# A vision block in one launch: TensorE's instructions for a batch's query tiles written out in a row, and an own tile for the local pass's probabilities

## The chip, the cores and the metric

The kernel runs on one core of a Trainium2 chip. Its engines work side by side, each with its own queue of instructions: TensorE (PE, its weight loads listed apart as PEld), VectorE (DVE), ScalarE (ACT), GpSimd (POOL), and SyncE (SP), which here issues DMAs. They wait for one another at semaphores. The metric is the time of one execution on the device in microseconds (us), the median of several runs.

## The reference

The input is `x` of 8 batches, 64 channels, 64 x 64 (float32). A dynamic 3 x 3 convolution turns it into `h`, 8 batches of 4096 tokens of 64 features. Then come masked attention and a layer of six experts, each added to `h`. The change lies in the attention, of which this matters:

```python
qkv = (x @ w_qkv).reshape(B, N, 3, H, hd).transpose(2, 0, 3, 1, 4)   # H = 8 heads, hd = 8
q, k, v = (qkv[0], qkv[1], qkv[2])
...
high_info = density > threshold
local = jnp.abs(pos[None, :] - pos[:, None]) < LOCAL_WINDOW          # 16
mask = jnp.where(local[None, :, :] | high_info[:, None, :], 0.0, NEG_INF)
attn = jnp.einsum('bhid,bhjd->bhij', q, k) * scale + mask[:, None, :, :]
attn = jax.nn.softmax(attn, axis=-1)
out = jnp.einsum('bhij,bhjd->bhid', attn, v)
```

A query sees the keys within 15 positions of it, and in addition all keys of its batch that count as dense in information.

## The kernel before

Stages run one after the other: convolution and norm, the choice of keys, projections, attention (`attend`), the router, the experts. `attend` takes from about 1.4 to 6.7 ms of the span.

The dense keys of a batch lie packed together, in `n` blocks of 256, where `n` is a number per batch that the kernel reads at run time (4 at least). The queries of a batch are `NQ` = 8 tiles of 512; each is worked on in `G` = 2 halves of four heads. One tile and one half make a **unit**: 8 x 8 x 2 = 128 units. In a unit:

- TensorE computes local scores for windows of 96 keys and 64 queries, on top of a mask (`local_mask`, L1004; `local_scores`, L1010), in two pairs of heads. ScalarE takes their exponentials (L1298) into `probs[0:96, 1]`, and TensorE multiplies these with the local values (`local_values`, L1080) into the PSUM tile `ps_o`.
- For each block of packed keys, TensorE makes scores (L1087), ScalarE their exponentials into `probs[:, 0]` and `probs[:, 1]` (L1310), one for each half of the block, eight instructions a block; TensorE adds the products with the values (L1093) to `ps_o`. GpSimd copies keys and values of a block to where TensorE reads them (L1491, L1497, L1503).
- Meanwhile TensorE makes the scores of the *next* unit once more (L984, and L969 and L973 for the local ones), from which VectorE takes each query's maximum (L1366, L1358). `maxima_found` and `turn_maxima` (L999) turn them into rows that ScalarE copies (L1283) into the next unit's queries, so that the exponentials need no subtraction.
- When the next unit begins, ScalarE copies `ps_o` out (`sums_out`, L1270), and the next unit's first stages divide and project it.

Each engine writes the same schedule, through `schedule`: a loop over the batches (`Fori(0, B)`), in it `lead`, then a loop over the tiles `q` from 0 to 6 with both halves in its body, then the last tile's two halves written out apart, since they have less to prepare. `Fori` makes a loop at run time, with a jump back. Inside `unit` the blocks in the middle are a loop as well, `Fori(1, n - 2)` for TensorE (L1197); the first and the last two blocks are written out.

The order at the end of a unit is written by hand. TensorE makes the last block's scores, the first pair of the *next* unit's local scores (`local_first`), and then the last values, `values(1, 0)` and `values(1, 1)`. The next unit starts with `local_mask(1, 0)`, waits until ScalarE has freed the bank of the first pair's first exponential (`s_pr`), makes `local_mask(1, 1)` and the second pair's scores, then the first key scores. ScalarE's unit begins with

```python
act.wait_ge(s_pv, pv)      # all values of the unit before are done
local(0)                   # two exponentials, L1298
sums_out(U, pv)            # L1270
local(1)
```

and its function for key exponentials waits, ahead of those into `probs[:, 1]`, for `s_pvl`, which says that the local values have read that half. SP loads the queries and keys of later units when semaphores say that their buffers are free (`s_fm`, `s_loc`, `s_ot`, `s_pvl`).

Of the kernel before, what the change touches and what calls it, by code (L numbers as in the profile page):

```python
# [29 lines left out]
PRIME = 32  # L30


class Sems:
# [19 lines left out]
    def settle(self, eng):  # L53


        eng.sem_inc(self.passed, 1)  # L56
# [655 lines left out]
def attend(nc, d, keep):  # L712
    G, HG = 2, NH // 2
    Q = 512
    NQ = NTOK // Q
    UNITS = B * NQ * G
    QW, KW = 64, 96
# [10 lines left out]
    LOCAL_BANKS = [(2, 0), (1, 2)]  # L728
# [6 lines left out]
    with ExitStack() as ctx:  # L735
        sb = lambda n, s, t=FP32: ctx.enter_context(nc.sbuf_tensor("a_" + n, s, t))
# [10 lines left out]
        ks = sb("ks", [128, 2, 2, CH], BF16)  # L747
        vs = sb("vs", [128, 2, HG * VW])
        probs = sb("probs", [128, 2, HG, Q])
        mx = sb("mx", [128, MAXIT + 1, HG * 4])  # L750
        nm = sb("nm", [128, 2, 2, 4])
        rest = sb("rest", [128, 2, 2, 4])
# [15 lines left out]
        ps_s = pb("ps_s", [128, 3, 512])  # L768
# [18 lines left out]
        class Count:  # L787
# [13 lines left out]
            def unit(self, U):  # L801
                self.e = self.eng.snap(self.reg_e)
                self.k = self.eng.snap(self.reg_k)
                self.z = self.eng.snap(self.reg_z)
                self.pr = self.eng.snap(self.k * 8 + (U * 4 + PRIME))
                self.pv = self.eng.snap(self.k * 2 + PRIME)
# [7 lines left out]
                self.eng.reg_add(self.reg_k, self.reg_k, self.n)  # L814
                self.eng.reg_add(self.reg_z, self.reg_z, self.n * 6)

        def schedule(eng, count, lead, unit):
            def one(T, g, ahead, ahead2):
                count.unit(T * G + g)
                unit(T, g, ahead, ahead2)  # L820
                count.unit_done(ahead, ahead2)

            with eng.Fori(0, B) as b:
                count.batch(b)
                lead(b)
                count.lead_done()
                with eng.Fori(0, NQ - 1) as q:
                    for g in range(G):
                        one(b * NQ + q, g, True, True)
                one(b * NQ + (NQ - 1), 0, True, False)  # L830
                one(b * NQ + (NQ - 1), 1, False, False)

# [125 lines left out]
        def _(pe):  # L958
            mm = nc.tensor.matmul
            count = Count(pe)  # L960
# [107 lines left out]
            def unit(T, g, ahead, ahead2):  # L1068
                U = T * G + g
# [3 lines left out]
                def local_values():  # L1073
                    pe.wait_ge(s_ot, PRIME + U + 1)
                    pe.wait_ge(s_vl, PRIME + (U + 1) * (16 * VL_DMAS))
                    pe.wait_ge(s_pr, pr + 4)
                    settle(pe)
                    for w in range(NW):
                        for h in range(HG):
                            last = mm(ps_o[32 * h:32 * h + VW, QW * w:QW * w + QW], vl[:, w, VW * h:VW * h + VW],  # L1080
                                      probs[0:KW, 1, h, QW * w:QW * w + QW], start=(w == 0), stop=False,
                                      skip_group_check=True)
                    last.then_inc(s_pvl, 1)

# [90 lines left out]
                if ahead:  # L1175
                    pe.wait_ge(s_mr, e + PRIME)
                    settle(pe)
                    maxima(1 - g, 1, 1)
                local_values()

                def sums():
# [64 lines left out]
            for h in range(HG):  # L1246
                last = mm(ps_o[32 * h:32 * h + 32, :], part128[:, :], ot[:, :], start=True, stop=True)
            last.then_inc(s_o0, 1)
            schedule(pe, count, lead, unit)
            e = pe.snap(count.reg_e)  # L1250
            pe.wait_ge(s_ot, PRIME + UNITS + 1)
            pe.wait_ge(s_mr, e + (PRIME - 1))
# [9 lines left out]
        @block.scalar  # L1262
        def _(act):
            count = Count(act)

            def sums_out(U, pv):
                act.wait_ge(s_on, PRIME + U)
                act.wait_ge(s_pv, pv)
                settle(act)
                nc.scalar.copy(ot[:, :], ps_o[:, :]).then_inc(s_ot, 1)  # L1270

            def turned_out(T):
                act.wait_ge(s_ont, PRIME + T + 1)
                act.wait_ge(s_fin, PRIME + T)
                settle(act)
                nc.scalar.copy(ont[:, :], ps_m[0:D, 1, 0, :]).then_inc(s_onc, 1)

            def maxima_rows(U, g):
                act.wait_ge(s_mt, PRIME + U + 1)
                settle(act)  # L1280
                for hh in range(2):
                    r = slice(64 * hh + LOW, 64 * hh + LOW + TURNED)
                    nc.scalar.copy(qe[r, g, :, :].rearrange("p j n -> p (j n)"), mt_b[r, :]).then_inc(s_row, 1)  # L1283

            def lead(b):
                maxima_rows(b * (NQ * G), 0)

            def unit(T, g, ahead, ahead2):
                U = T * G + g
                n, pr, pv = count.n, count.pr, count.pv  # L1290

                def local(jj):
                    act.wait_ge(s_sc, pr + (2 * jj + 2))
                    settle(act)
                    if jj == 1:
                        act.sem_inc(s_loc, 1)
                    for hh in range(2):
                        nc.scalar.activation(probs[0:KW, 1, 2 * jj + hh, :], ps_s[0:KW, LOCAL_BANKS[jj][hh], :],  # L1298
                                             ACT.Exp).then_inc(s_pr, 1)

                def pair(it, p, banks):
                    c, jj = p // 2, p % 2
                    if jj == 0:
                        act.wait_ge(s_pv, pv + it * 2 + (c - 1))
                        if c == 1:
                            act.wait_ge(s_pvl, PRIME + U + 1)
                    for hh in range(2):
                        act.wait_ge(s_sc, pr + it * 8 + (2 * p + hh + 5))
                        settle(act)
                        nc.scalar.activation(probs[:, c, 2 * jj + hh, :], ps_s[:, banks[hh], :],  # L1310
                                             ACT.Exp).then_inc(s_pr, 1)

                act.wait_ge(s_pv, pv)
                local(0)
                sums_out(U, pv)
                local(1)
                for p in range(4):
                    pair(0, p, PAIR_BANKS[p])
                for p in range(2):
                    pair(1, p, PAIR_BANKS[p])  # L1320
                if g == 0:
                    turned_out(T)
                for p in range(2, 4):
                    pair(1, p, PAIR_BANKS[p])
                with act.Fori(2, n - 1) as it:
                    for p in range(4):
                        pair(it, p, PAIR_BANKS[p])
                end = n - 1
                for p in range(2):
                    pair(end, p, PAIR_BANKS[p])  # L1330
                pair(end, 2, END_BANKS[2])
                if ahead:
                    maxima_rows(U + 1, 1 - g)
                pair(end, 3, END_BANKS[3])

            act.wait_ge(s_o0, PRIME + 1)
            schedule(act, count, lead, unit)
            k = act.snap(count.reg_k)
            sums_out(UNITS, act.snap(k * 2 + PRIME))
            turned_out(B * NQ)  # L1340
# [613 lines left out]
def program(nc, d, out):  # L1954

    nc_dram = lambda n, s, t=FP32: nc.dram_tensor(n, s, t, kind="Internal").ap()
    d["h_dram"] = nc_dram("h_dram", [B, NTOK, D])
    d["tok_dram"] = nc_dram("tok_dram", [B * NTOK, D])
    d["tokc_dram"] = nc_dram("tokc_dram", [B * NTOK, D])
    d["pen_dram"] = nc_dram("pen_dram", [2 * B, TP], BF16)  # L1960
    d["op_dram"] = nc_dram("op_dram", [2 * B, 128, 6, TP], BF16)
    d["v_dram"] = nc_dram("v_dram", [2 * B, TP, NH * (HD + 1)])
    d["h1_dram"] = nc_dram("h1_dram", [B * NTOK, D])
    with ExitStack() as ctx:
        keep = {}
        sb = lambda n, s, t=FP32: ctx.enter_context(nc.sbuf_tensor(n, s, t))
        keep["nit"] = sb("nit", [1, B], I32)
        keep["ident"] = sb("ident", [128, 128])
        with ExitStack() as early:
            sb = lambda n, s, t=FP32: early.enter_context(nc.sbuf_tensor(n, s, t))  # L1970
            keep["xn_all"] = sb("xn_all", [128, PAIRS, C + C * W])
            keep["std2"] = sb("std2", [128, PAIRS, C])
            keep["grad"] = sb("grad", [128, PAIRS, C])
            keep["pos"] = sb("pos", [128, PAIRS * C], U32)
            keep["one_rows"] = sb("one_rows", [128, 1])
            conv_norm(nc, d, keep)
            select_keys(nc, d, keep)
            project(nc, d, keep)
        attend(nc, d, keep)
        keep["xt_all"] = ctx.enter_context(nc.sbuf_tensor("xt_all", [128, (BLOCKS + 1) * QUADS, 128], FP32))  # L1980
        keep["rw"] = ctx.enter_context(nc.sbuf_tensor("rw", [128, BLOCKS * TOK_BLOCK, E], FP32))
        route(nc, d, keep)
        experts(nc, d, out, keep)
# [21 lines left out]
```

## Time and profile before

| what | value |
|---|---|
| time before, median of 3 runs | 7639.18 us (7633.58 to 7642.79) |
| the profiled execution's own time | 7631.2 us |
| its span, first to last instruction | 7629.5 us |
| TensorE, VectorE, ScalarE, GpSimd busy | 78%, 64%, 56%, 28% |
| mean granted clock of TensorE | 0.816 |

The profile is of one execution. "Busy" counts an engine's own work and not its waits, branches or register instructions. A wait is listed under the engine that waited and under what ended it; "issue" means that the profile shows nothing that the engine waited for. In views in order of time neighbouring instructions of one kind are merged into a row, and the idle time in brackets is that before its first.

### The profile page before, as it was taken

The numbers are of one execution on the slowest core, as the hardware profiler recorded it, in microseconds if no ns is written. First come the engines' busy times: TensorE is split into PE (matmuls) and PEld (weight loads), VectorE is DVE, ScalarE is ACT, GpSimd is POOL, SyncE is SP. The second block draws the span as 40 slices with busy tenths as digits, with TensorE's granted clock in tenths as the row PEclk, the third lists the DMA queues.
The fourth block names the chain that finished last, engine by engine and source line by source line (L and its number), as shares of the span: only waits on it lengthen the run. The fifth ranks groups of instructions, "written<-read, shape, count | busy, mean of one in ns | idle before, by whom it ended". The sixth has DMA issues, their size and how long they took to land. (4 is left out here: it accounts for less than half of the span.)

```text
span 7629.5 us, 216339 instructions
## 1 busy us (share of the span) xinstructions
PE 5920.2 (78%) x65070; PEld 2773.6 (36%) x65071; DVE 4847.6 (64%) x5231; ACT 4282.4 (56%) x7527; POOL 2130.2 (28%) x5154
## 2 busy tenths in 40 slices
PE   1321979488788888888888888888788888864997
PEld 1221657233333333333333333333333333332554
DVE  5565434477677767775775776777677577744554
ACT  0000545366577767775775676667577766742443
POOL 0002740122222222222222222222222222202888
PEclk6655555688789989898998898889899888976999
DMA  4531977311010101001110110111101011110000
GB/s 82 100 60 39 264 177 162 66 24 25 20 34 20 24 18 32 22 21 32 25 24 21 37 24 21 35 25 24 31 20 24 20 23 24 23 47 12 28 27 28
DMA packets 673628, 335.85 MB, mean 44 GB/s; under 512 B 536840, under 2 KB 611656, under 8 KB 672456
## 3 DMA queue, kind: packets, MB, share of 16 engines
q1 hardware_dynamic: 598984, 300.70, 17.7%
q10 hardware_dynamic: 65792, 16.78, 1.1%
q8 instruction: 556, 9.11, 0.5%
q0 software_dynamic: 8192, 8.40, 0.4%
q14 instruction: 104, 0.85, 0.0%
HBM read 186.35 MB, written 136.85 MB: 42 GB/s over the span
## 5 line engine op out<-in xcount | busy, mean ns | idle before, releaser
L1366 DVE TENSOR_REDUCE a_mx<-a_ps_m 128x1024 f32 (+1 forms) x2752 | 3229.6, 1220 | 1180.6 <-PE a_ps_m L984 1109.2
L1310 ACT ACTIVATE a_probs<-a_ps_s 128x512 f32<-128x512 f32 x5504 | 2972.1, 595 | 870.3 <-PE a_ps_s L1087 800.5
L1093 PE MATMUL a_ps_o<-a_probs,a_vs 128*9 128x256 f32 x22016 | 1778.1, 392 | 11.5 <-ACT a_probs L1310 10.7
L1087 PE MATMUL a_ps_s<-a_qe,a_ks 64*128 64x512 bf16 x5504 | 1312.7, 414 | 201.7 <-ACT a_probs L1298 122.1
L984 PE MATMUL a_ps_m<-a_km,a_qm 64*128 64x256 bf16 x11008 | 1271.4, 299 | 130.9 <-DVE a_mx L1366 92.2
L1497 POOL COPY a_ks<-a_kc 128x256 bf16 x1376 | 550.7, 400 | 2207.4 <-PE a_ps_s L1087 1340.7
L1491 POOL COPY a_km<-a_kc 128x256 bf16 x1392 | 557.0, 400 | 1454.8 <-PE a_ps_m L984 1179.8
L1087 PEld LDWEIGHTS a_ps_s<-a_qe,a_ks 64*128 64x128 bf16 x5504 | 354.5, 95 | 1350.0 <-issue 1014.1
L984 PEld LDWEIGHTS a_ps_m<-a_km,a_qm 64*128 64x128 bf16 x11008 | 549.2, 98 | 535.8 <-issue 356.1
L1093 PEld LDWEIGHTS a_ps_o<-a_probs,a_vs 128*9 128x9 f32 x22016 | 355.2, 89 | 545.4 <-issue 396.2
L1298 ACT ACTIVATE a_probs<-a_ps_s 96x512 f32<-96x512 f32 x512 | 275.8, 588 | 486.2 <-PE a_ps_o L1093 313.1
L1004 PE MATMUL a_ps_s<-a_band_k,a_identb 128*96 128x512 bf16 x512 | 221.8, 446 | 360.2 <-ACT a_qe L1283 136.8
L219 PE MATMUL df<-xn_all,shift 128*128 x128 | 63.4, 659 | 473.2 <-DVE xn_all L294 473.2
L1503 POOL COPY a_vs<-a_vc 128x36 f32 x1376 | 292.8, 213 | 405.8 <-PE a_ps_o L1093 393.9
L1358 DVE TENSOR_REDUCE a_mx<-a_ps_m 128x8 f32<-128x768 f32 x256 | 234.0, 953 | 210.4 <-PE a_ps_m L973 206.9
L1865 DVE TENSOR_TENSOR f_mix<-f_op,rw 128x384 f32<-128x384 f32 x256 | 141.5, 553 | 308.2 <-PE f_op L1947 306.0
L705 DVE TENSOR_TENSOR rest<-qk,part 128x512 f32<-128x512 f32 x128 | 88.7, 693 | 379.8 <-ACT part L652 379.8
L1920 ACT ACTIVATE f_a<-f_up,f_b 128x512 f32<-128x512 f32 x192 | 131.9, 687 | 302.9 <-PE f_up L1939 302.9
L685 PEld LDWEIGHTS vp<-wv,xt 65*128 65x128 f32 x1024 | 250.0, 334 | 132.3 <-issue 132.3
L628 POOL DMA_INDIRECT tokc_dram<-xn_all,pos x256 | 256.2, 1001 | 115.2 <-issue 115.2
L1891 POOL TENSOR_TENSOR f_tmp<-f_b,rw 128x384 f32<-128x384 f32 x256 | 204.1, 828 | 257.5 <-DMA f_b<-in_expert_b 257.5
L1283 ACT COPY a_qe<-a_ps_s 8x1024 bf16<-8x1024 bf16 x256 | 256.8, 1003 | 24.5 <-PE a_ps_s L999 12.2
(240 smaller groups left out, 6007.3 us busy)
## 6 DMA issues: line engine op xcount, KB each, us to landing
op_dram<-part SPq DMA_DIRECT2D x224, 256.0 KB
v_dram<-vt SPq DMA_DIRECT2D x64, 288.0 KB, 5.1
a_kl<-op_dram SPq DMA_DIRECT2D x256, 68.0 KB
op_dram<-part SPq DMA_DIRECT2D x32, 512.0 KB
a_qm<-op_dram SPq DMA_DIRECT2D x256, 64.0 KB, 1.9
a_qe<-op_dram SPq DMA_DIRECT2D x256, 64.0 KB, 1.9
xs<-in_x SPq DMA_DIRECT2D x16, 1008.0 KB
a_vl<-v_dram SPq DMA_DIRECT2D x128, 72.0 KB, 2.6
```

What stands on the lines that cost most here:

```text
L628: pool.indirect_dma_start(out=d["tokc_dram"], out_offset=bass.IndirectOffsetOnAxis(ap=pos[:, k:k + 1], axis=0), in_=xn_all[:, p, C + c * W ...
L685: last = nc.tensor.matmul(vp[:, c, VW * q:VW * q + VW], xt[:, c, 128 * q:128 * q + 128], wv[:, :, :].rearrange("c h e -> c (h e)"), start= ...
L984: last = mm(ps_m[:, slot, hh, ITER * i:ITER * i + ITER], qm[half(hh), g, j, 128 * sub:128 * sub + 128], km[half(hh), j, :], start=True, st ...
L1087: mm(ps_s[:, (banks or PAIR_BANKS)[p][hh], :], ks[half(hh), c, jj, :], qe[half(hh), g, jj, :], start=True, stop=True).then_inc(s_sc, 1)
L1093: last = mm(ps_o[32 * h:32 * h + VW, n0:n0 + Q // 2], vs[:, c, VW * h:VW * h + VW], probs[:, c, h, n0:n0 + Q // 2], start=False, stop=end, ...
L1283: nc.scalar.copy(qe[r, g, :, :].rearrange("p j n -> p (j n)"), mt_b[r, :]).then_inc(s_row, 1)
L1298: nc.scalar.activation(probs[0:KW, 1, 2 * jj + hh, :], ps_s[0:KW, LOCAL_BANKS[jj][hh], :], ACT.Exp).then_inc(s_pr, 1)
L1310: nc.scalar.activation(probs[:, c, 2 * jj + hh, :], ps_s[:, banks[hh], :], ACT.Exp).then_inc(s_pr, 1)
L1366: v.tensor_reduce(out, ps_m[:, slot, :, :].rearrange("p hh (i n) -> p hh i n", i=2), AX.X, ALU.max).then_inc(s_mr, entries)
L1491: g_.tensor_copy(km[:, j, :], kc[:, ds(count.b % 2, 1), 2 * g + j, ds(at * ITER, ITER)].rearrange("p a n -> p (a n)")).then_inc(s_stage, 1)
L1497: g_.tensor_copy(ks[:, c, :, :], kc[:, ds(count.b % 2, 1), 2 * g:2 * g + 2, ds(it * ITER + CH * c, CH)] .rearrange("p a j n -> p (a j) n") ...
L1503: g_.tensor_copy(vs[:, c, :], vc[:, ds((count.b % 2) * NCH + it * 2 + c, 1), HG * VW * g:HG * VW * (g + 1)].rearrange("p a v -> p (a v)")) ...
```

## The change

`attend` gets one more tile, `probs_l`, for the exponentials of the local scores. ScalarE writes them there, TensorE's local values read them there, and the waits change with it: at the head of a unit ScalarE waits for the local values of the unit before (`s_pvl`) in place of all values of the unit before (`s_pv`), and the wait for `s_pvl` ahead of the key exponentials goes. `sums_out` keeps its own wait for `s_pv`.

`schedule` gets an argument `straight`. With it the loop over `q` runs when the program is written and not when it is executed, so that seven tiles' instructions stand in a row. TensorE alone uses it; the other engines keep the loop, and all keep the loop over batches and those inside a unit.

```diff
         probs = sb("probs", [128, 2, HG, Q])
+        probs_l = sb("probs_l", [KW, HG, Q])
...
-        def schedule(eng, count, lead, unit):
+        def schedule(eng, count, lead, unit, straight=False):
...
-                with eng.Fori(0, NQ - 1) as q:
-                    for g in range(G):
-                        one(b * NQ + q, g, True, True)
+                if straight:
+                    for q in range(NQ - 1):
+                        for g in range(G):
+                            one(b * NQ + q, g, True, True)
+                else:
+                    with eng.Fori(0, NQ - 1) as q:
+                        for g in range(G):
+                            one(b * NQ + q, g, True, True)
                 one(b * NQ + (NQ - 1), 0, True, False)
                 one(b * NQ + (NQ - 1), 1, False, False)
...
                             last = mm(ps_o[32 * h:32 * h + VW, QW * w:QW * w + QW], vl[:, w, VW * h:VW * h + VW],
-                                      probs[0:KW, 1, h, QW * w:QW * w + QW], start=(w == 0), stop=False,
+                                      probs_l[:, h, QW * w:QW * w + QW], start=(w == 0), stop=False,
                                       skip_group_check=True)
...
-            schedule(pe, count, lead, unit)
+            schedule(pe, count, lead, unit, straight=True)
...
                     for hh in range(2):
-                        nc.scalar.activation(probs[0:KW, 1, 2 * jj + hh, :], ps_s[0:KW, LOCAL_BANKS[jj][hh], :],
+                        nc.scalar.activation(probs_l[:, 2 * jj + hh, :], ps_s[0:KW, LOCAL_BANKS[jj][hh], :],
                                              ACT.Exp).then_inc(s_pr, 1)
...
                     if jj == 0:
                         act.wait_ge(s_pv, pv + it * 2 + (c - 1))
-                        if c == 1:
-                            act.wait_ge(s_pvl, PRIME + U + 1)
...
-                act.wait_ge(s_pv, pv)
+                act.wait_ge(s_pvl, PRIME + U)
                 local(0)
                 sums_out(U, pv)
                 local(1)
```

## Rows read from the trace of the kernel before

**Rows 1.** The page: engines, and a group of instructions (line, count, busy us, mean ns).

```profile
span 7629.5 us, 216339 instructions
...
PE 5920.2 (78%) x65070; PEld 2773.6 (36%) x65071; DVE 4847.6 (64%) x5231; ACT 4282.4 (56%) x7527; POOL 2130.2 (28%) x5154
...
L1310 ACT ACTIVATE a_probs<-a_ps_s 128x512 f32<-128x512 f32 x5504 | 2972.1, 595 | 870.3 <-PE a_ps_s L1087 800.5
```

**Rows 2.** Stretches: us, busy PE, PEld, DVE, ACT, POOL, PE's granted clock, DMA.

```profile
2976.80:2984.00 7.20, 3.30 (x39) 1.29 (x31) 1.22 (x1) 2.63 (x5) 0.90 (x3) 0.83 0.05 9
3018.50:3024.50 6.00, 3.90 (x60) 1.76 (x61) 1.94 (x2) 3.27 (x7) 0.90 (x3) 1.00 0.01 3
...
2979.39:3022.67 43.28, 37.44 (x498) 15.91 (x498) 31.91 (x33) 31.27 (x58) 11.16 (x36) 0.92 0.08 18
3022.67:3063.09 40.42, 35.67 (x499) 15.35 (x498) 32.06 (x34) 30.57 (x56) 11.17 (x36) 0.96 0.11 26
```

**Rows 3.** VectorE in order of time: start, length, operation, count, idle before.

```profile
2995.28 16.44 DVE L1366 TENSOR_REDUCE a_mx<-a_ps_m 128x1024 f32 x14 [0.74 <-PE a_ps_m L984]
...
3020.97 1.23 DVE L1366 TENSOR_REDUCE a_mx<-a_ps_m 128x4 f32<-128x1024 f32 x1 [1.76 <-PE a_ps_m L984]
3025.02 2.46 DVE L1366 TENSOR_REDUCE a_mx<-a_ps_m 128x4 f32<-128x1024 f32 x2 [2.82 <-PE a_ps_m L984]
```

**Rows 4.** TensorE and its weight loads in order of time, from g=0 to g=1.

```profile
3019.40 0.55 PE L1010 MATMUL a_ps_s<-a_qe,a_kl 64*96 64x64 bf16 x16
...
3020.75 0.62 PE L1093 MATMUL a_ps_o<-a_probs,a_vs 128*9 128x256 f32 x8
...
3022.75 0.55 PE L1010 MATMUL a_ps_s<-a_qe,a_kl 64*96 64x64 bf16 x16
...
3026.04 1.90 PE L1080 MATMUL a_ps_o<-a_probs,a_vl 96*9 96x64 f32 x64
...
3021.30 0.12 PEld L1004 LDWEIGHTS a_ps_s<-a_band_k,a_identb 128*96 128x96 bf16 x1 [0.43 <-issue]
3022.41 0.12 PEld L1004 LDWEIGHTS a_ps_s<-a_band_k,a_identb 128*96 128x96 bf16 x1 [0.99 <-issue]
```

**Rows 5.** ScalarE in order of time at the same seam.

```profile
3021.70 1.08 ACT L1298 ACTIVATE a_probs<-a_ps_s 96x512 f32<-96x512 f32 x2 [2.49 <-PE a_ps_o L1093]
3022.67 0.58 ACT L1270 COPY a_ot<-a_ps_o 128x512 f32<-128x512 f32 x1
3023.49 1.08 ACT L1298 ACTIVATE a_probs<-a_ps_s 96x512 f32<-96x512 f32 x2 [0.24 <-PE a_ps_s L1010]
```

**Rows 6.** The waits: engine, line, what ended them; us in total, times, longest us.

```profile
PEld a_ps_s L1087 <- issue: 1014.1, 1987, 1.3
...
ACT a_probs L1298 <- PE a_ps_o L1093: 313.1, 120, 3.9
...
PE a_ps_s L1004 <- issue: 132.7, 48, 3.3
...
PE a_ps_s L1004 <- ACT a_probs L1298: 48.1, 80, 0.8
```

**Rows 7.** TensorE and its weight loads in order of time, where q jumps back.

```profile
2977.38 0.62 PE L1093 MATMUL a_ps_o<-a_probs,a_vs 128*9 128x256 f32 x8
2980.95 0.74 PE L1004 MATMUL a_ps_s<-a_band_k,a_identb 128*96 128x512 bf16 x2 [2.95 <-issue]
2981.62 0.85 PE L1010 MATMUL a_ps_s<-a_qe,a_kl 64*96 64x64 bf16 x16
...
2985.87 1.89 PE L1080 MATMUL a_ps_o<-a_probs,a_vl 96*9 96x64 f32 x64
...
2981.27 0.12 PEld L1004 LDWEIGHTS a_ps_s<-a_band_k,a_identb 128*96 128x96 bf16 x1 [0.21 <-issue]
```

**Rows 8.** TensorE in order of time, from g=1 to g=0 behind the loop.

```profile
3402.56 0.62 PE L1093 MATMUL a_ps_o<-a_probs,a_vs 128*9 128x256 f32 x8
3403.11 0.42 PE L1004 MATMUL a_ps_s<-a_band_k,a_identb 128*96 128x512 bf16 x1
```

## The prediction

> **What bounds the kernel now.** I read the page first, then the waits, then the instructions in order of time around the place where one unit of attention ends and the next begins (a seam, below). The profiled execution's span is 7629.5 us; TensorE is busy 78% of it, VectorE 64%, ScalarE 56% [rows 1]. In two neighbouring units of the attention stage, of 43.28 and 40.42 us, TensorE is busy 37.44 and 35.67 us, VectorE 31.91 and 32.06 us [rows 2]. No engine is full, so the question is which wait ends last, stretch by stretch.
>
> In the middle of a unit it is VectorE: 14 maxima of 1.17 us follow one another in 16.44 us without a gap [rows 3]. Nothing in the change touches that stretch. At a seam all engines stand. VectorE is idle 1.76 and then 2.82 us before its next maxima, each time for TensorE [rows 3]. So what shortens TensorE's way across the seam should shift the whole next unit, VectorE's full stretch with it, and I add up seams.
>
> There are two kinds of seam. At that of 3021 us (from g=0 to g=1, inside the body of the q loop) TensorE issues its last value matmuls at 3020.75 and the weights of the first local mask at 3021.30, but those of the second mask only at 3022.41 [rows 4]. ScalarE had been free since 3019.21 and waited 2.49 us for those last values before it took exponentials of scores that were ready: they go into `probs[:, 1]`, which the last values still read [rows 5]. Only behind these two exponentials does it copy the sums out, at 3022.67, and take the second pair at 3023.49 [rows 5]. Over the kernel ScalarE waits 313.1 us in 120 such places, and TensorE waits 48.1 us in 80 places for the bank that the first of the two exponentials frees [rows 6].
>
> At the seam of 2977 us (from g=1 to g=0, where the q loop jumps back) the last values start at 2977.38 and the first mask only at 2980.95, after 2.95 us of idle time that no semaphore explains ("issue") [rows 7]. This wait is there 48 times, 132.7 us in all, longest 3.3 [rows 6]. 48 is 8 batches times the 6 jumps back of a loop of 7. At the seam of 3403 us, also from g=1 to g=0, but where the loop has run out and TensorE goes on to the instructions behind it, the mask follows the last values after 0.55 us [rows 8]. The same two halves meet in both; what differs is the jump. By the Trainium skill ("Runtime: NRT & Kernel Launch", Instruction fetch mechanics) a taken branch to a target outside the small window of instructions must fetch its page before it goes on; by that rule too, code in a row has no such stall.
>
> **The change part by part.**
>
> *The jump back.* 48 jumps disappear, each with a mean of 132.7 / 48 = 2.76 us of idle time [rows 6]: 132.7 us. The jump of the batch loop stays. Register work for the unit's counts stays as well, less the loop's own; the seam of 3403 us shows that it hides behind running matmuls, so I cost it at nothing.
>
> *What the jump does to the clock.* Around the jump the granted clock is 0.83, around the other seam 1.00 [rows 2]. From the second local scores to the local values TensorE takes 2985.87 - 2981.62 = 4.25 us behind the jump and 3026.04 - 3022.75 = 3.29 us at the other seam [rows 4, 7]: 0.96 us more. Other seams may have slow matmuls of their own with or without the jump, so the bounds are 0 and 0.96, and I take the middle, 0.5: 48 x 0.5 = 24 us.
>
> *The tile of its own.* ScalarE's local exponentials now wait for the local values of the unit before, which lie most of a unit back (they start at 2985.87 for the seam of 3021 [rows 7]), and for the local scores. Those start at 3019.40 and last 0.55 [rows 4], so the exponentials start near 3020.2 instead of 3021.70, and end (1.08 long) near 3021.25, before the last values do. Then two things move. The copy of the sums follows the values directly, about 1 us earlier, at 3021.7 to 3022.3. And TensorE's second mask no longer waits for a bank: its weights follow the first mask's after 0.33 us, as at the jump (2980.95, 2981.27), and not after 1.11 us (3021.30, 3022.41) [rows 4, 7]. The second local scores then end 0.78 us earlier, near 3022.5, and ScalarE, free at 3022.3, takes them at once. All that follows hangs on the first of these exponentials, as its bank is that of the first key scores: maxima, local values, and through them the next unit. So 0.78 us for each seam where TensorE waits for that bank. Of the 80 such waits I leave out the 8 at a batch's first unit, whose exponentials wait for the scores themselves, and take 72: 72 x 0.78 = 56 us. Behind a jump the second mask doesn't wait today, but only since the jump took longer; with the jump gone, the tile keeps this wait from coming back, which is why the jump's full 2.76 counts.
>
> *The other edits.* The wait for `s_pvl` leaves the second pair of key exponentials; TensorE issues the scores of that pair after the local values anyway, so it is worth nothing. The new wait at the head of a unit is long fulfilled when ScalarE comes to it. Behind it are queued the copy of the sums and the exponentials, for which SP's loads of `qe` and `kl` wait; all of it comes earlier, and those loads have most of a unit of 40 us before they are read. The order of SP's queue and of GpSimd's stays.
>
> *The sum.* 132.7 + 24 + 56 = 213 us. Does all of it arrive? From the last values to the local values the seam of 2977 us takes 8.49 us and that of 3021 us 5.29, a difference of 3.20 [rows 4, 7]; their units last 43.28 and 40.42 us, a difference of 2.86 [rows 2]. So about 0.9 passes in that pair, though the two halves don't do quite the same work. Between 0.9 and 1 I take 0.935: 199 us. Against the profiled execution's own 7631.2 us that gives 7432; its time is 8.0 us under the median of the runs, so against the median of 7639.2 it is 7440 us.
>
> **The rivals.**
>
> *The tile gives nothing* (chance 0.12). Something else would set the second mask or the second exponentials: ScalarE still has to copy the sums between the two pairs, and the slack that I found there is a mere 0.2 us. Then each seam costs what that of 3021 us does today: 48 x (2.76 - 0.78) + 24 = 119 us less, 7520 us. For it speaks that small slack; against it, that ScalarE takes the second pair 0.19 us after the modelled end of its scores (3022.75 + 0.55), so the scores rule it and not the copy, which had ended at 3023.25 [rows 4, 5].
>
> *The row gives nothing* (0.06). The idle time behind the jump would be TensorE's sequencer at the unit's counts, or code in a row would meet late fetches in other places. Then only the 72 seams gain: 56 us, 7583 us. Against it speaks the seam of 3403 us, which has the counts and no jump [rows 8].
>
> *The gain is half taken back in the unit* (0.07). VectorE's full stretch would start no earlier, as its own order or GpSimd's staging holds it. At half of 199 that is 7540 us. Against it: VectorE idles before its first blocks, and for TensorE [rows 3].
>
> *Slower: the inner loop's jumps begin to stall* (0.05). The loop over key blocks inside each unit stays a loop, but the batch loop now has 14 copies of it in place of the q loop's 2. If at a copy the jump back found its target gone, it would cost what the q loop's does. ScalarE's 5504 exponentials, 8 per block, are 688 blocks in 128 units, 16 units a batch, so the 8 batches have 43 blocks a unit together [rows 1]; the inner loop runs n-3 times and jumps back n-4 times, in all 43 - 32 = 11 jumps for each of 14 units: 154. With all of them at 2.76 us that is 425 us, and the kernel takes 7440 + 425 = 7865 us; it is slower as soon as 199 / 2.76 = 72 of the 154 stall. Against it: behind this jump come the weights of a key score, and of the 1987 times that these waited for issue none took over 1.3 us [rows 6], at all four places where the loop stands today. The same section of the Trainium skill speaks of a window of two pages, by which a loop body across a page's edge could stall at each turn; the traces show no such stall so far.
>
> *No change at all* (0.02): what the seams give would be lost before VectorE's full stretch.
>
> **How the numbers follow.** My forecast has 0.68. Its own range goes from 7639 - 251 = 7388 us (the clock at 0.96, the 1 us of the copy in place of 0.78 at the 72, and everything passing: 132.7 + 46 + 72) to 7478 us (no clock term, 0.85 passing: 161 us). To hold 8 in 10 the range reaches past the first rival to the third: 7385 to 7540 us. Within 0.2% (15 us) is what a measurement of this kernel hardly tells from no change. Faster by over 0.2%: 0.68 + 0.12 + 0.06 + 0.07 = 0.93; within it 0.02; slower 0.05.
>
> **What the profile after would show.** TensorE's wait for issue before L1004's like (132.7 us, 48 times) is gone, and no other line's waits for issue grow by as much. ScalarE's wait for the values before the local exponentials (313.1 us) goes, and a shorter one stands before the copy of the sums. TensorE's 48.1 us before the second mask go. All seams inside a batch look alike, with 0.33 us between the masks' weights. Waits for issue of over 2 us before the key scores' weights would be the stalling inner loop. A VectorE whose idle time shrinks by less than the seams do would prove the passing wrong. What would make me wrong most: a copy of the inner loop that stalls, or a wait of ScalarE that I took for slack.

## The result, and the profile after

| kernel | median | runs | ratio to before, 95% interval |
|---|---|---|---|
| before | 7636.38 us | 7631.93 to 7642.79, 4 | |
| after | 7218.08 us | 7210.86 to 7250.28, 4 | 0.9462 (0.9433 to 0.949) |

The kernel is 418 us faster, 5.5%, where 199 us were forecast; the time lies far below the range (7385 us). The profiled execution after is the slowest of its runs, 7250.28 us with a mean granted clock of 0.845, where the faster ones have 0.849 to 0.852. Its span is 381 us shorter than that of before.

The page after; first the engines, then the group of the local-value matmuls as the view by lines has it (count, busy us, mean ns):

```profile
span 7248.6 us, 215443 instructions
...
PE 5712.1 (79%) x65070; PEld 2685.9 (37%) x65071; DVE 4848.8 (67%) x5231; ACT 4290.0 (59%) x7527; POOL 2133.0 (29%) x5154
...
q8 instruction: 444, 7.27, 0.4%
...
L1086 PE MATMUL a_ps_o<-a_probs_l,a_vl 96*9 96x64 f32 x8192 | 193.0, 266 | 0.1
```

and of before the two rows that answer to the last ones:

```profile
q8 instruction: 556, 9.11, 0.5%
...
L1080 PE MATMUL a_ps_o<-a_probs,a_vl 96*9 96x64 f32 x8192 | 241.7, 308 | 0.1
```

VectorE and ScalarE do their work in the same time as before. TensorE doesn't: the same 65070 matmuls keep it busy 208 us less (5920.2 before), and among them the same 8192 local ones take 48.7 us less. Over the attention stage alone (columns as in [rows 2]; first before, then after):

```profile
1450.00:6728.00 5278.00, 4529.14 (x59084) 1882.35 (x59088) 3697.11 (x3946) 3605.11 (x6471) 1287.63 (x4131) 0.88 0.12 25
```

```profile
1450.00:6348.00 4898.00, 4317.86 (x59084) 1794.44 (x59080) 3696.42 (x3944) 3609.98 (x6470) 1288.69 (x4130) 0.93 0.12 27
```

380 us, that is everything, come from this stage, and the granted clock in it is 0.93 and not 0.88. The waits after (columns as in [rows 6]):

```profile
PEld a_ps_s L1093 <- issue: 997.7, 1936, 1.1
...
DVE a_mx L1370 <- PE a_ps_m L990: 747.1, 700, 21.9
...
ACT a_probs_l L1304 <- PE a_ps_s L1016: 177.1, 256, 2.3
...
PE a_ps_s L1010 <- ACT a_probs_l L1304: 2.3, 8, 0.3
```

The three waits that the change was to remove [rows 6] are gone: TensorE's 132.7 us of issue before the local mask has no successor at all, ScalarE's 313.1 us for the last values neither, and of TensorE's 48.1 us for the bank 2.3 us stand. The key scores' weights wait at most 1.1 us for issue; by the prediction's own sign, no copy of the inner loop stalls. VectorE's wait for TensorE's maxima was 1109.2 us before and is 747.1 us: 362 of the 381 us are VectorE's idle time, as the reading by seams wanted. The instruction queue carried 112 packets less, 2.3 for each jump that went.

A seam after, from g=0 to g=1, TensorE and then ScalarE (columns as in [rows 3]; it answers to [rows 4, 5], with the same unit of the same batch behind it):

```profile
2892.37 0.62 PE L1099 MATMUL a_ps_o<-a_probs,a_vs 128*9 128x256 f32 x8
2892.91 0.63 PE L1010 MATMUL a_ps_s<-a_band_k,a_identb 128*96 128x512 bf16 x2
2893.48 0.55 PE L1016 MATMUL a_ps_s<-a_qe,a_kl 64*96 64x64 bf16 x16
...
2896.86 1.08 PE L1086 MATMUL a_ps_o<-a_probs_l,a_vl 96*9 96x64 f32 x64
...
2898.41 0.40 PE L1099 MATMUL a_ps_o<-a_probs,a_vs 128*9 128x256 f32 x4
```

```profile
2891.70 1.08 ACT L1304 ACTIVATE a_probs_l<-a_ps_s 96x512 f32<-96x512 f32 x2 [0.65 <-PE a_ps_s L1016]
2893.14 0.59 ACT L1276 COPY a_ot<-a_ps_o 128x512 f32<-128x512 f32 x1 [0.36 <-PE a_ps_o L1099]
2894.23 1.08 ACT L1304 ACTIVATE a_probs_l<-a_ps_s 96x512 f32<-96x512 f32 x2 [0.50 <-PE a_ps_s L1016]
```

From the start of the last values to the local values it is 4.49 us, against 5.29 [rows 4]: 0.80 us, where 0.78 were forecast. The former jump's seam has the same order up to there: last values at 2852.94, both masks at 2853.49, 2.95 us of idle time gone. So the two moves on the path have the size that I gave them. What I hadn't priced is in the fourth row: the 64 local-value matmuls last 1.08 us here, and 1.90 us before [rows 4]. Of the kernel before, the view by source line gives 218, 311 and 315 ns as shortest, median and longest of one; of after, 216, 275 and 314 ns. Those are TensorE's two levels, 2.4 and 1.2 GHz, as the granted clock shows: around the local values of before it is 1.00 in the stretch ahead of them and 0.50 in theirs, and 1.00 in that of after (columns as in [rows 2]; before, before, after):

```profile
3025.00:3026.00 1.00, 0.60 (x6) 0.23 (x5) 0.98 (x1) 1.00 (x3) 0.00 (x0) 1.00 0.15 49
3026.00:3028.00 2.00, 2.00 (x68) 1.75 (x68) 1.47 (x2) 0.79 (x2) 0.90 (x3) 0.50 0.21 53
2896.00:2898.00 2.00, 1.71 (x71) 1.25 (x73) 1.99 (x2) 1.61 (x4) 0.83 (x3) 1.00 0.30 61
```

Sorting the 128 units by the length of that run, all 128 are slow (over 1.6 us) before, which 241.7 / 128 = 1.89 us confirms; after, 56 are fast (under 1.3 us), 66 slow, 6 between.

To place the gain I added up, over all units, the way from the end of the last values to the local values (the head) and from there to the unit's last values (the body). The 127 heads went from 1068.8 to 811.8 us, the 128 bodies from 4200.0 to 4078.3 us: 257 and 122 us. The heads behind a former jump went from 7.75 to 4.16 us on the mean, the 72 others inside a batch from 5.15 to 3.98, and the 7 between batches stayed at 46.6. In the bodies of before the granted clock was at its low level for 558 us in all, in those of after for 290.

### The profile page after: what moved, and what is told of

Same layout as the page of the kernel before. It is cut to its first block and busy times, and to the rows that moved or that the text cites. A ratio compares the mean times of both kernels' runs of the same rounds, so it can differ in the third digit from the quotient of the medians.

```text
span 7248.6 us, 215443 instructions
## 1 busy us (share of the span) xinstructions
PE 5712.1 (79%) x65070; PEld 2685.9 (37%) x65071; DVE 4848.8 (67%) x5231; ACT 4290.0 (59%) x7527; POOL 2133.0 (29%) x5154
## 3 DMA queue, kind: packets, MB, share of 16 engines
q0 software_dynamic: 8192, 8.40, 0.4%
## 5 line engine op out<-in xcount | busy, mean ns | idle before, releaser
L1370 DVE TENSOR_REDUCE a_mx<-a_ps_m 128x1024 f32 (+1 forms) x2752 | 3230.9, 1220 | 814.8 <-PE a_ps_m L990 747.1
L1099 PE MATMUL a_ps_o<-a_probs,a_vs 128*9 128x256 f32 x22016 | 1755.0, 388 | 11.6 <-ACT a_probs L1314 10.7
L1093 PE MATMUL a_ps_s<-a_qe,a_ks 64*128 64x512 bf16 x5504 | 1241.4, 396 | 219.9 <-ACT a_probs_l L1304 120.5
L990 PE MATMUL a_ps_m<-a_km,a_qm 64*128 64x256 bf16 x11008 | 1200.6, 287 | 132.5 <-DVE a_mx L1370 92.2
L990 PEld LDWEIGHTS a_ps_m<-a_km,a_qm 64*128 64x128 bf16 x11008 | 524.4, 96 | 513.8 <-issue 339.7
L1304 ACT ACTIVATE a_probs_l<-a_ps_s 96x512 f32<-96x512 f32 x512 | 275.8, 588 | 177.1 <-PE a_ps_s L1016 177.1
L1010 PE MATMUL a_ps_s<-a_band_k,a_identb 128*96 128x512 bf16 x512 | 196.2, 426 | 167.8 <-ACT a_qe L1289 137.4
```

Source lines behind the costliest of these rows:

```text
L990: last = mm(ps_m[:, slot, hh, ITER * i:ITER * i + ITER], qm[half(hh), g, j, 128 * sub:128 * sub + 128], km[half(hh), j, :], start=True, st ...
L1093: mm(ps_s[:, (banks or PAIR_BANKS)[p][hh], :], ks[half(hh), c, jj, :], qe[half(hh), g, jj, :], start=True, stop=True).then_inc(s_sc, 1)
L1099: last = mm(ps_o[32 * h:32 * h + VW, n0:n0 + Q // 2], vs[:, c, VW * h:VW * h + VW], probs[:, c, h, n0:n0 + Q // 2], start=False, stop=end, ...
L1304: nc.scalar.activation(probs_l[:, 2 * jj + hh, :], ps_s[0:KW, LOCAL_BANKS[jj][hh], :], ACT.Exp).then_inc(s_pr, 1)
L1370: v.tensor_reduce(out, ps_m[:, slot, :, :].rearrange("p hh (i n) -> p hh i n", i=2), AX.X, ALU.max).then_inc(s_mr, entries)
```

## The experiments

Ten kernels ran, each timed in three rounds beside the kernel before.

| run | edit | median | ratio to before, 95% interval | fast / slow local-value runs | clock in the stage | bodies, of them at the low clock (us) |
|---|---|---|---|---|---|---|
| before | | 7636 us | | 0 / 128 | 0.88 | 4200, 558 |
| after | | 7218 us | 0.9462 (0.9433 to 0.949) | 56 / 66 | 0.93 | 4078, 290 |
| e1_row_only | the row alone | 7438.03 us | 0.9748 (0.9728 to 0.9769) | 13 / 108 | 0.91 | 4151, 490 |
| e2_tile_only | the tile alone | 7532.98 us | 0.9871 (0.9854 to 0.9887) | 20 / 95 | 0.89 | 4168, 475 |
| e3_wait_copy | after, a wait more | 7444.64 us | 0.9754 (0.9735 to 0.9773) | 10 / 111 | 0.91 | 4150, 481 |
| e4_filler | after, one filler | 7181.64 us | 0.9412 (0.9396 to 0.9428) | 77 / 43 | 0.95 | 4032, 188 |
| e6_two_fillers | after, two fillers | 7104.76 us | 0.9305 (0.9289 to 0.932) | 124 / 4 | 0.97 | 3964, 17 |
| e7_filler_before | before, one filler | 7561.88 us | 0.9903 (0.9887 to 0.992) | 16 / 106 | 0.90 | 4160, 461 |
| e8_batches_row | one filler, batches in a row | 7150.95 us | 0.9364 (0.9348 to 0.938) | 72 / 49 | 0.95 | 4037, 195 |
| e9_pairs_of_tiles | after, 16 jumps | 7321.04 us | 0.9592 (0.9576 to 0.9608) | 52 / 68 | 0.93 | 4096, 305 |
| e10_all | two fillers, batches in a row | 7073.88 us | 0.9262 (0.9247 to 0.9277) | 126 / 2 | 0.97 | 3956, 10 |
| e11_two_before | before, two fillers | 7522.68 us | 0.9852 (0.9836 to 0.9869) | 81 / 47 | 0.92 | 4056, 210 |

(The local-value runs between fast and slow are left out of the counts. The last three columns are of the profiled execution. The kernel before, timed beside each, had medians from 7630.7 to 7639.6 us, so that a difference between two rows carries some us of that.) The bodies' length follows their time at the low clock from row to row.

**The parts apart.** e1 is the kernel before with `schedule(pe, ..., straight=True)`; e2 is the kernel after without it:

```diff
-            schedule(pe, count, lead, unit, straight=True)
+            schedule(pe, count, lead, unit)
```

> The kernel before with TensorE's instructions in a row, and the shared probabilities tile kept. Theory C (the clock): the row removes the jump's idle time, so that the seams from g=1 to g=0 become like the others, 7.7 to 5.2 us from the last values to the local values; 48 x 2.5 = 120 us less, near 7516 us. The idle time at the remaining wait for the shared tile still lets the clock fall, so all 128 rows of 64 local-value matmuls stay at 1.9 us and the stretch from the local values to the last values of a unit stays at its length. Rival F (the row itself makes the inside of units quicker, by fewer page fetches): the 122 us by which that stretch shrank over all units come as well, near 7394 us.

> The kernel after with the loop over q kept for TensorE, so the tile of its own alone. Theory C: the seams with a jump stay at 7.7 us; the other 72 shrink by 1.2 us each (86 us), and at about half of them the clock holds and the local-value matmuls take 0.65 us and not 1.9, some 40 to 80 us more: 7470 to 7510 us. The gains of this run and of the row alone then add up to about 250 us, well short of the 418 of both. Theory of my prediction (no clock in it): 72 x 0.78 = 56 us, 7580 us. Rival F: 86 us, 7550 us, and all 64-matmul runs stay at 1.9 us.

The row alone gives 193 us, the tile alone 98 us, both 418 (7636.38 - 7218.08): 127 us more than their sum; the intervals of the three ratios are 13 to 22 us wide to each side, and by the spans of the profiled executions it is 91 us (381 - 196 - 95). Two effects make that up. Behind a jump the wait for the bank is hidden, as the prediction says; the row alone brings it back, and its waits show it, at all 128 seams (here after e1, then the jump in e2, 2.87 us each):

```profile
PE a_ps_s L1009 <- ACT a_probs L1303: 92.4, 128, 0.8
```

```profile
PE a_ps_s L1010 <- issue: 137.8, 48, 3.7
```

By the heads: 145 us less with the row, 57 with the tile, 257 with both, so 55 us of the surplus lie there; 48 x (1.11 - 0.04) = 51 us is what the hidden bank wait would give (0.04 us is the distance that the masks' weights now have). The bodies give the other part: 49, 32 and 122 us, 41 us of surplus. As single numbers both expectations under theory C missed. The row alone was not 120 but 193 us: the heads gave 145, and the bodies, which were to keep their length, 49, as the clock held in 13 units and rose to 0.91 in the stage. The tile alone gave 98 us and not 126 to 166: 20 units hold the clock and not half of 72. Rival F as it was stated is out, as its 122 us did not come with the row. A small part of it isn't: 69 us less at the low clock would save the bodies of e1 about 35 us at twice the speed (an estimate), and no run says where the other 14 come from.

**A wait more.** If the clock matters, idle time at the seam must cost more than its own length.

```diff
                 local_mask(1, 0)
+                pe.wait_ge(s_ot, PRIME + U + 1)
                 pe.wait_ge(s_pr, pr + 1)
```

> The kernel after with one more wait: TensorE's second local mask also waits for the copy of the sums. That delays it by about 0.8 us at 120 seams, 96 us. Theory C: the longer idle time lets the clock fall at nearly all seams again, so the stretch behind it loses its 122 us too: near 7430 us. Rival F: only the wait itself, 7315 us.

```profile
PE a_ps_s L1010 <- ACT a_ot L1277: 98.6, 128, 1.4
```

A wait of 98.6 us in all costs 227 us (7444.64 - 7218.08), 2.3 times its length, or 1.9 times by the spans of the profiled executions (192 us), and the fast units fall from 56 to 10. In those executions the heads grew by 122 us and the bodies by 72, and the bodies' time at the low clock from 290 to 481 us.

**Work added in the waits.** The contrary: no wait shorter, but TensorE busy in it. A tile `zt` of zeros (bfloat16) is multiplied with itself and added to the sums, five times a unit (`FILL` = 5), where TensorE waits for the maxima rows.

```diff
+                for _ in range(FILL):
+                    mm(ps_o[0:32, :], zt[:, 0:32], zt[:, :], start=False, stop=False, skip_group_check=True)
                 if ahead:
                     local_first(T + g, 1 - g, U + 1, after)
```

> The kernel after with five matmuls of zeros (32 x 512, added to the sums, so no result changes) put where TensorE waits about 1.2 us for the maxima rows ahead of the next unit's first local mask. Theory C: TensorE does more work in the same waits, the granted clock holds at more seams than the 56 of 128, and the 66 slow local-value runs lose 1.24 us each: up to 82 us less, near 7140 us. Rival F (the clock has no part): not faster than 7218 us, and slower by what of 5 x 0.2 to 0.4 us sticks out of the wait, up to 0.9 us x 120 = 108 us.

36 us less with 640 matmuls more; the sign is theory C's, the size half of its bound, with 77 fast units in place of 56. The second filler, three matmuls a unit (`FILL2` = 3), stands ahead of the first key scores, where TensorE waits for ScalarE. It writes zeros over sums that have been copied out, so a wait for that copy stands before it:

```diff
                 first = pe.snap(pr + 3)
+                pe.wait_ge(s_ot, PRIME + U + 1)
+                for _ in range(FILL2):
+                    mm(ps_o[0:32, :], zt[:, 0:32], zt[:, :], start=True, stop=True, skip_group_check=True)
                 pe.wait_ge(s_pr, first)
```

> The kernel of the run with one filler, with three more matmuls of zeros where TensorE waits 0.93 us for ScalarE ahead of the first key scores. Theory C (idle time at the seam costs clock beyond its own length): the slow runs of local-value matmuls, 43 of 128 with one filler, become fewer still; up to 43 x 1.24 = 53 us less than 7182, near 7140 us. Rival F: three matmuls of 0.2 to 0.4 us more on the way to the local values and nothing for them: 7182 to 7250 us.

124 of 128 units are fast, and the median of one local-value matmul is 219 ns (min, median and max, the view by source line):

```profile
L1088 PE MATMUL a_ps_o<-a_probs_l,a_vl x8192: 215/219/312, 1458.7 to 6185.2; 96*9 96x64 f32 x200
```

The stage has a clock of 0.97 and lasts 4759 us; with one filler it was 4832. The heads barely changed (795.2 to 786.7 us), the bodies fell from 4032.2 to 3963.9 us: the gain comes with the clock and not with a shorter wait. The kernel is 77 us faster than with one filler, more than the 53 us that theory C had as its bound: the bound counted the slow stretch for 1.24 us in 43 units, but the bodies' time at the low clock fell from 188 to 17 us.

**The fillers without the change.** Is the clock to be had without the row and the tile?

> The kernel before with the same five matmuls of zeros, but neither the row nor the tile of its own. Theory C: the idle time at its seams, 2.8 us at the jump and about 1 at the others, lies behind the filler and stays, so the local-value matmuls stay slow nearly everywhere: within 30 us of 7631. Rival G (the filler's gain has nothing to do with the length of the seam): 37 us less, as it brought to the kernel after.

> The kernel before with both fillers. Theory C, as the run with one filler left it: the jump's 2.8 us let the clock fall whatever else is done, but the 80 other seams can hold it, 80 x 1.24 = 99 us less than 7562: near 7465 us, with about 80 fast runs of local-value matmuls. Rival H (the idle time at the shared tile is enough to let it fall): within 30 us of 7562, nearly all runs slow.

Mostly not. One filler gave 74 us, more than either theory allowed: the units with a fast local-value run are just 16, but the stage's clock rose from 0.88 to 0.90 in all, and the bodies' time at the low clock fell from 558 to 461 us. Two gave 117 us. The count of fast units is the one that theory C named, 81 to its 80, but the time isn't (7523, not 7465): behind a jump the second filler runs at the low clock, on the path, and the 48 heads there grew from 7.58 us with one filler to 9.12. Where no jump stands inside a batch, all 72 units are fast; of the 48 behind a jump 45 are slow, whatever the fillers do. The bank wait alone, with the waits around it filled, does not lower the clock; the jump does.

**What a jump costs.** Sixteen jumps in place of none, with a body of twice the length:

```diff
-                    for q in range(NQ - 1):
-                        for g in range(G):
-                            one(b * NQ + q, g, True, True)
+                    for g in range(G):
+                        one(b * NQ, g, True, True)
+                    with eng.Fori(0, 3) as i:
+                        for q in range(2):
+                            for g in range(G):
+                                one(b * NQ + i * 2 + (q + 1), g, True, True)
```

> The kernel after, but TensorE's seven tiles as one written out and a loop of three turns with two tiles in its body: 16 jumps back in place of 48 or none. Theory J (a jump to a distant target costs a fetch, whatever the length of the body): 16 waits for issue before the local mask of 2.8 us, and 16 x about 3.8 us with the clock, 61 us more than 7218: 7280 us. Rival K (the cost grows with the length of the body that is jumped over): 16 waits of 5.6 us, 7330 us. Rival L (what stalls is not the jump but the unit's counts at run time): no long wait, 7218 us.

```profile
PE a_ps_s L1013 <- issue: 42.1, 16, 3.0
```

2.63 us a jump, as with the shorter body: the cost goes by the jump, not by the length of what it leaps, and rivals K and L are out by their waits (5.6 us each, and none). The time was 7321 us, 41 over theory J's and near K's 7330, so it alone would have misled. 103 us for 16 jumps is 6.4 us each, and the 48 jumps of e2 against the kernel after, (7532.98 - 7218.08) / 48, are 6.6 us each; by the spans of the profiled executions it is 4.2 and 6.0. A jump's price is well over its idle time, 1.6 to 2.4 times. That the idle time is the fetch of instructions fits the queue that carries them: 468 packets here, 444 without the jumps and 556 with 48. In 46 of the 48 waits of the kernel before, one of its packets starts in the wait or at most 0.3 us ahead of it; at the seam of 2977 us it starts at 2977.94 and takes 1.42 us. The Trainium skill ("Runtime: NRT & Kernel Launch", Instruction fetch mechanics) has a taken branch wait for a fetch when its target lies outside the current window of pages, and the packets agree with it. It stays argued: no run took the fetch away and kept the jump.

**A faster version.** With the loop over the batches written out as well, for TensorE alone:

```diff
-            with eng.Fori(0, B) as b:
+            def batch(b):
...
+            if straight:
+                for b in range(B):
+                    batch(b)
+            else:
+                with eng.Fori(0, B) as b:
+                    batch(b)
```

> The kernel of the run with one filler, with TensorE's loop over the batches written out in a row too. Its 7 jumps cost 28.7 us of waits for issue before the first window mask in the kernel after: 7182 - 25 = about 7157 us, if a row of 8 times the length is fetched as smoothly. Rival: late fetches in the long row, no gain or a loss.

> The kernel after with both fillers and with TensorE's batches in a row as well. The second filler brought 77 us to the kernel with one, the batches' row 31 us; the two act in different places, so 7105 - 30 = 7075 us. Rival: the batches' row gained by the clock too, which is full now, and only the 28 us of its waits are left to gain, or less: 7080 to 7105 us.

31 us each time for 7 jumps, with 28.7 us of waits for issue ahead of a batch's first maxima scores in the kernel after, and nothing lost by a row eight times as long. e10 is the best of all: 7073.88 us, 144 us under the kernel after.

## Why the prediction was wrong

**The jump back**: right. 48 waits gone, 132.7 us of them, no new wait for issue in the row. Their idle time is per jump, as e9 shows.

**The tile of its own**: right in mechanism and nearly in size, 0.80 us for 0.78 at the seam that the prediction walked through. Both exponentials, the copy and the second scores moved as written, and the second mask follows after 0.04 us where I had 0.33. That behind a jump the wait is only hidden was right too, and is 51 to 55 us of the surplus of the two parts together.

**What the jump does to the clock**: here it failed. The term was 48 x 0.5 = 24 us with 0 and 46 as its bounds; the clock gave some 170 us. Two things were wrong with it. I counted it for the seams with a jump alone, and wrote that others "may have slow matmuls of their own with or without the jump", as if these were given. They were the same effect: all 128 seams of before ran their local values at the low level (1.90 and 1.89 us in [rows 4, 7]), the bank wait's no less than the jump's. And I measured it only as far as the start of the local values. The clock was low on behind that point: at the seam of 3021 us the first key values come 2.79 us after the start of the local values, and at the same seam after 1.55 us (2896.86 to 2898.41). 1.24 us for each unit that keeps its clock, and 0.8 of it stands in the rows that I had chosen, as the length of one row. The row of 1.00 for the clock around that seam [rows 2] misled me: its stretch ended at 3024.50, and the clock fell near 3026. It was also one of the better seams: the 64 heads of its kind lasted 5.12 us on the mean, 2.35 of them at the low clock. Within the head and behind a jump alone, the 0.5 us were about right.

Of the profiled 381 us, the row's idle time is 133 us, the bank wait 72 x 0.85 = 61 us (the mean of 0.80 and the 0.9 at the second scores' start, 2.00 to 1.11 us behind the last values), the shorter distance of the masks behind former jumps 48 x 0.29 = 14 us. What is left, some 170 us, is the clock: the bodies' 122 us, and some 50 of the heads' 257, about half of it behind former jumps (48 x 3.59 - 133 - 14 = 25) and half at the other seams. These shares are worked out from seams and not measured apart. Of the other 37 us up to 418, 32 are that the profiled execution after was slower than its kernel's median, with a lower clock. That the clock is the cause is shown by e3, which moves it by idle time, by e6, which moves it by work with the heads unchanged, and by e11, which holds it at the seams without a jump alone.

**What passes**: I took 0.935, against a worry that VectorE's full stretch would hold the gain back. VectorE's idle time gave 362 us of 381, and the bodies, which would have grown if a unit took back what its head gained, fell by 122 us. So about all passes; the share wasn't measured apart from the clock.

**The rivals**: none occurred. The slack of 0.2 us in ScalarE's copy held (it waits 0.50 us for the second scores at the seam shown), the row fetched smoothly, and the inner loop's jumps didn't stall in 14 places, nor in e8 in 112. All of them, like my range, took the clock as a small matter; no rival had the clock held in the units' bodies too, and to hold it the range would have had to reach to about 7200 us.

## What to carry to other kernels

Where TensorE waits at a recurring seam, look at the length of the same matmul on both sides of it before pricing the wait: if it nearly doubles, the wait costs its own length and the slow stretch behind it, here 1.9 to 2.3 times its length in all. Shorten such waits together, as one that stays can keep the clock down for the others: the row alone held it in 13 units and the tile alone in 20, both in 56. Where a wait can't go, harmless matmuls in it can be worth their place, if they end before the wait does (behind a jump they didn't, and cost 1.5 us a seam); and a loop with a long body pays for each jump, so write it out where the engine has nothing to hide it.

## What the runs showed of the hardware

In the kernel before, waits of about a microsecond at a seam were enough for the lower clock. TensorE's idle times around the seam of 3021 us are 1.10 us for the maxima rows, 0.72 for the bank and 0.93 for the first key scores; its local values ran at a granted clock of 0.50 and a median of 311 ns a matmul. With fillers in the first and the third of these places and the bank wait left (e11), all 64 seams of that kind ran their local values at 1.00; behind the jump's wait of up to 3.0 us 45 of 48 did not. The Trainium skill ("TensorE: Matmul & The Clock Gate", Part 1) has a clock of two levels, set by how busy the engine has been; the granted clocks of 0.50 and 1.00, with medians of 311 and 219 ns, agree with two levels. 640 matmuls more made the kernel faster by 36 us, 1024 more by 113.
